# Two feed forwards: one plain fp32 product per output instead of two products of rounded parts

## What was changed

The activations stay whole in fp32 (`x_whole`, `h_whole`), and each output gets one fp32 product. The copies that rounded, the subtractions, and the `hi`/`lo` buffers and semaphores go. The codes of the first feed forward are read as fp32. The second feed forward reads its weights in `offsets`, where VectorE's transposes leave them; GpSimd's two copies go, and TensorE waits for the transposes (the up weights at the start, the down weights at the first down product). Its first four chunks are made in two parts of 128 rows, the first part as soon as its rows are there. The lags fall from 3 and 4 to 2 and 3.

```diff
-LAG0, LAG1 = 3, 4
+LAG0, LAG1 = 2, 3
...
-                    for part, ready in enumerate((z.xT_hi, z.xT_lo)):
-                        pe.wait_ge(ready, (1, TOT)[part])
...
+                    for t, ready in enumerate((z.first_kept, z.xT_kept)):
+                        pe.wait_ge(ready, 1)
                         for u in range(BUFS):
                             for k in range(KD):
-                                last = pe.matmul(bank[2 + u][:, 0:HALF], ups[0][:, k, u * P:(u + 1) * P], inputs[part][:, k, :],
-                                                 start=(k == part == 0), stop=(k == KD - 1 and part == 1))
+                                last = pe.matmul(bank[2 + u][:, t * P:(t + 1) * P], ups[0][:, k, u * P:(u + 1) * P],
+                                                 inputs[:, k, t * P:(t + 1) * P], start=(k == t == 0), stop=(k == KD - 1 and t == 1))
...
                             for k in range(KD):
-                                for part in range(2):
-                                    last = pe.matmul(to, weights[:, k, i * P:(i + 1) * P],
-                                                     inputs[part][:, k, half * HALF:(half + 1) * HALF],
...
+                                last = pe.matmul(to, weights[:, k, i * P:(i + 1) * P], inputs[:, k, half * HALF:(half + 1) * HALF],
+                                                 start=(m == k == 0), stop=(m == len(ups) - 1 and k == KD - 1))
...
-                    pe.wait_ge(z.h_ready, u - lag + 1)
+                    pe.wait_ge(z.h_whole, u - lag + 1)
+                    if halves == 1 and i == 0:
+                        pe.wait_ge(g.fp4_rounded, 2 * BACK_PARTS)
                     for t in range(2):
-                        for part in range(2):
...
+                        last = pe.matmul(to[:, t * D:(t + 1) * D], h_whole[:, (u - lag) % BUFS, t * P:(t + 1) * P], downs[:, i, :],
+                                         start=(halves == 2 and i == 0 and t == first), stop=(i == KI - 1 and t == end))
...
-            for m in range(2):
-                pool.wait_ge(g.fp4_rounded, BACK_PARTS * (m + 1))
-                pool.tensor_copy(w4_natural(m), offsets[m].rearrange("p n k -> p (n k)")).then_inc(g.fp4_ready, 1)
...
-                copy(hidden[:, u % BUFS, 0, :], h_whole[:, u % BUFS, :]).then_inc(z.h_hi, 1)
...
-                dve.tensor_tensor(hidden[:, u % BUFS, 1, :], h_whole[:, u % BUFS, :],
-                                  hidden[:, u % BUFS, 0, :].bitcast(F32), ALU.subtract).then_inc(z.h_ready, 1)
```

More of the change, by code:

```diff
@@ L180, in __init__ @@
         self.fp4_rounded = sem("fp4_rounded")
-        self.fp4_ready = sem("fp4_ready")
 class Mla(Norm):
@@ L225, in __init__ @@
         else:
-            self.first_hi = sem(stage + "_first_hi")
+            self.first_kept = sem(stage + "_first_kept")
         self.xs_T = sem(stage + "_xs_T")
-        self.xT_hi = sem(stage + "_xT_hi")
-        self.xT_lo = sem(stage + "_xT_lo")
+        self.xT_kept = sem(stage + "_xT_kept")
         self.h_in = sem(stage + "_h_in")
         self.h_whole = sem(stage + "_h_whole")
-        self.h_hi = sem(stage + "_h_hi")
-        self.h_ready = sem(stage + "_h_ready")
         self.h_used = sem(stage + "_h_used")
@@ L355, in build @@
         codes = [r.take([KD * I]) for _ in range(3)]
-        wg, wu = (codes[m].rearrange("p (k i) -> p k i", k=KD) for m in range(2))
-        wd = codes[2].rearrange("p (i d) -> p i d", i=KI)
+        wg, wu = (codes[m].bitcast(F32).rearrange("p (k i) -> p k i", k=KD) for m in range(2))
+        wd = codes[2].bitcast(F32).rearrange("p (i d) -> p i d", i=KI)
         pT_at = At(arena)
@@ L379, in build @@
         row_mask = view(arena, o_end, [T])
-        assert o_end + T <= a.at
+        x_whole = view(arena, o_end + T, [KD, T])
+        x_whole1 = x_whole[:, :, 0:TO]
+        assert o_end + T + KD * T <= a.at
         nmax, psum, weight, ssq, lnr, rms = (a.take([2, TT]) for _ in range(6))
@@ L386, in build @@
         f, r = At(arena), At(arena_r)
[L387 to L391, removed]
+        q_at = 2 * KD * T + 2 * KD * TO
         gate = f.take([BUFS, HALF])
@@ L396, in build @@
         offsets = [o.take([NB, BS]) for _ in range(2)]
+        w4_up = offsets[0].rearrange("p n k -> p (n k)").rearrange("p (k i) -> p k i", k=KD)
+        w4_down = offsets[1].rearrange("p n k -> p (n k)").rearrange("p (i d) -> p i d", i=KI)
         xoT = f.take([KD, TO])
@@ L412, in build @@
         k_stack, q_stack = r.take([HN, T]), r.take([H, TO])
-        r = At(arena_r, q_at)
-        x_parts1 = [r.take([KD, TO]) for _ in range(2)]
-        h_parts1 = r.take([BUFS, 2, TO])
         ctx1 = f.take([NG, TO])
@@ L420, in build @@
         assert f.at <= fp4_at
-        def w4_natural(m):
-            return (w4_up, w4_down)[m].rearrange("p a b -> p (a b)")
         def probs_of(hh, q):
@@ L581, in _ @@
                 fp4_scale(m)
-            pool.wait_ge(m2.k_spread, 2 * HG)
-            pool.wait_ge(m2.q_spread, 2 * HG)
-            for m in range(2):
-                pool.wait_ge(g.fp4_rounded, BACK_PARTS * (m + 1))
-                pool.tensor_copy(w4_natural(m), offsets[m].rearrange("p n k -> p (n k)")).then_inc(g.fp4_ready, 1)
         @block.tensor
@@ L804, in _, with ffn @@
             project(1, 3, range(EARLY, NP)).then_inc(z.proj_out, 1)
-            def ffn(z, halves, inputs, hidden, ups, downs, lag):
+            def ffn(z, halves, inputs, ups, downs, lag):
                 steps = halves * KI
                 if halves == 1:
-                    for part, ready in enumerate((z.xT_hi, z.xT_lo)):
-                        pe.wait_ge(ready, (1, TOT)[part])
-                        if part == 0:
-                            pe.wait_ge(z.first_hi, 1)
+                    for t, ready in enumerate((z.first_kept, z.xT_kept)):
+                        pe.wait_ge(ready, 1)
                         for u in range(BUFS):
                             for k in range(KD):
-                                last = pe.matmul(bank[2 + u][:, 0:HALF], ups[0][:, k, u * P:(u + 1) * P], inputs[part][:, k, :],
-                                                 start=(k == part == 0), stop=(k == KD - 1 and part == 1))
-                            if part:
+                                last = pe.matmul(bank[2 + u][:, t * P:(t + 1) * P], ups[0][:, k, u * P:(u + 1) * P],
+                                                 inputs[:, k, t * P:(t + 1) * P], start=(k == t == 0), stop=(k == KD - 1 and t == 1))
+                            if t:
                                 last.then_inc(z.h_in, 1)
@@ L826, in ffn @@
                         if i == 0:
-                            pe.wait_ge(z.xT_hi, half + 1)
-                            pe.wait_ge(z.xT_lo, half + 1)
+                            pe.wait_ge(z.xT_kept, half + 1)
                         if u >= BUFS:
@@ L835, in ffn @@
                             for k in range(KD):
-                                for part in range(2):
-                                    last = pe.matmul(to, weights[:, k, i * P:(i + 1) * P],
-                                                     inputs[part][:, k, half * HALF:(half + 1) * HALF],
-                                                     start=(m == k == part == 0), stop=(m == len(ups) - 1 and k == KD - 1 and part == 1))
+                                last = pe.matmul(to, weights[:, k, i * P:(i + 1) * P], inputs[:, k, half * HALF:(half + 1) * HALF],
+                                                 start=(m == k == 0), stop=(m == len(ups) - 1 and k == KD - 1))
                         last.then_inc(z.h_in, 1)
@@ L846, in ffn @@
                     half, i = divmod(u - lag, KI)
-                    pe.wait_ge(z.h_ready, u - lag + 1)
+                    pe.wait_ge(z.h_whole, u - lag + 1)
+                    if halves == 1 and i == 0:
+                        pe.wait_ge(g.fp4_rounded, 2 * BACK_PARTS)
                     for t in range(2):
-                        for part in range(2):
[L851 to L854, removed]
+                        to, first, end = (bank[6 + half], 0, 1) if halves == 2 else (bank[6 + t], t, t)
+                        last = pe.matmul(to[:, t * D:(t + 1) * D], h_whole[:, (u - lag) % BUFS, t * P:(t + 1) * P], downs[:, i, :],
+                                         start=(halves == 2 and i == 0 and t == first), stop=(i == KI - 1 and t == end))
                         if halves == 1 and i == KI - 1 and t == 0:
@@ L859, in _ @@
             pe.wait_ge(g.ints_cast, 3 * CAST_PARTS)
-            ffn(f1, 2, x_parts, h_parts, (wg, wu), wd, LAG0)
+            ffn(f1, 2, x_whole, (wg, wu), wd, LAG0)
             z = m2
@@ L1086, in _ @@
             keep_busy(BUSY[1])
-            pe.wait_ge(g.fp4_ready, 2)
-            ffn(f2, 1, x_parts1, h_parts1, (w4_up,), w4_down, LAG1)
+            pe.wait_ge(g.fp4_rounded, BACK_PARTS)
+            ffn(f2, 1, x_whole1, (w4_up,), w4_down, LAG1)
         @block.scalar
@@ L1218, in _, with inputs_whole @@
```

(26 more changed lines are left out.)

## The program it belongs to

```python
x = layernorm(x + mla(x))                 # x: (4, 512, 256)
# first feed forward: integer codes, I = 1024
g = x @ ((gate_w - 128) * gate_scale[:, None]).T
u = x @ ((up_w - 128) * up_scale[:, None]).T
x = layernorm(x + (silu(g) * u) @ ((down_w - 128) * down_scale[:, None]).T)
x = layernorm(x + mha(x))
# second feed forward: both weights rounded to MXFP4 in blocks of 32 (on the chip)
h = gelu(x @ fp4(up_kernel) + up_bias)    # 256 -> 1024
x = layernorm(x + h @ fp4(down_kernel) + down_bias)
```

## Where the time went without the edit

| | us |
|---|---|
| median of three runs | 242.63 (242.36 to 260.75) |
| profiled execution's own time | 241.79 |
| its span (slowest core) | 240.0 |
| spans of the eight cores | 237.7 to 240.0 |
| TensorE busy with products | 222.3 (93%) |
| VectorE busy | 178.4 (74%) |
| ScalarE busy | 134.8 (56%) |
| GpSimd busy | 118.1 (49%) |

### One profiled run, no edit

How to read it: one execution, slowest core, us unless ns; L and a number is a source line. 1 busy time by engine, 2 the same in 40 slices (tenths; PEclk the granted TensorE clock), 3 DMA queues, 4 the chain that set the end, 5 groups by cost and what they waited for, 6 DMA issues and landing times.

```text
span 240.0 us, 4436 instructions; the slowest of 8 cores (237.7 to 240.0 us)
## 1 busy us (share of the span) xinstructions
PE 222.3 (93%) x1534; PEld 164.1 (68%) x1534; DVE 178.4 (74%) x453; ACT 134.8 (56%) x391; POOL 118.1 (49%) x122
## 2 busy tenths in 40 slices
PE   7799996999999999999999999999997988897992
PEld 2467673677565666666667678999886776675781
DVE  0177799865976989898984966768775778958544
ACT  2164556365472819283746094666657578772493
POOL 0010137655794967767595001241059999993000
PEclk9999999999999999999999999999999799999997
DMA  6999926905050000007000000000000000000001
GB/s 156 197 318 345 341 107 194 333 3 175 3 176 0 3 1 1 0 0 283 25 0 4 0 1 3 0 3 0 0 3 0 0 4 0 3 1 3 0 0 45
DMA packets 5318, 16.38 MB, mean 68 GB/s; under 512 B 816, under 2 KB 1712, under 8 KB 4656
## 3 DMA queue, kind: packets, MB, share of 16 engines
q1 hardware_dynamic: 4720, 12.95, 16.9%
q0 software_dynamic: 432, 3.15, 4.0%
q10 hardware_dynamic: 144, 0.01, 0.1%
HBM read 15.84 MB, written 0.26 MB: 67 GB/s over the span
## 4 chain that ended last, share of the span: by engine, by line
PE 67%; DVE 14%; ACT 6%; DMA 4%; SPq 3%; issue 3%; POOL 1%; DVEq 0%; ACTq 0%
PE banks L679 12%; PE banks L712 8%; PE banks L694 7%; PE banks L837 7%; PE banks L852 5%; DMA late<-in_wqT 4%; PE banks L731 3%; DVE banks L1722 3%; ACT arena_r L1094 3%; PE banks L640 2%; PE banks L723 2%; PE banks L1022 2%; PE banks L892 1%; PE banks L654 1%; PE banks L658 1%
## 5 line engine op out<-in xcount | busy, mean ns | idle before, releaser
L519 POOL TENSOR_TENSOR arena<-arena 128x128 f32<-128x128 f32 (+1 forms) x64 | 47.7, 758 | 43.0 <-DVE arena L1482 42.4
L1094 ACT ACTIVATE arena<-banks 128x512 f32<-128x512 f32 (+3 forms) x68 | 29.3, 457 | 50.1 <-PE banks L694 36.4
L679 PE MATMUL banks<-arena 128*128 128x128 f32 (+3 forms) x128 | 44.2, 442 | 0.5 <-ACT arena L1094 0.5
L1170 ACT ACTIVATE arena<-banks,arena 128x128 f32<-128x128 f32 (+1 forms) x64 | 33.7, 533 | 9.4 <-DVE arena L1465 9.3
L1465 DVE TENSOR_REDUCE arena<-banks 128x1 f32<-128x128 f32 (+1 forms) x64 | 29.3, 481 | 10.6 <-PE banks L680 10.3
L551 POOL TENSOR_TENSOR late<-late,arena 128x2048 f32<-128x2048 f32 x6 | 25.5, 4256 | 9.1 <-DVE x_tok L1394 8.8
L694 PE MATMUL banks<-consts,arena 128*128 128x128 f32 x160 | 26.3, 280 | 2.1 <-POOL arena L519 1.1
L694 PEld LDWEIGHTS banks<-consts,arena 128*128 128x128 f32 x160 | 16.8, 141 | 14.3 <-issue 7.4
L679 PEld LDWEIGHTS banks<-arena 128*128 128x128 f32 x128 | 19.9, 191 | 2.3 <-issue 1.4
L511 POOL TENSOR_SCALAR arena_r<-arena_r 128x256 fp32r<-128x256 f32 x24 | 20.8, 882 | 0.1
L1473 DVE COPY arena<-banks 128x384 f32<-128x384 f32 (+1 forms) x32 | 19.3, 606 | 1.7 <-PE banks L694 1.6
(11 more groups left out here) (176 smaller groups left out, 449.0 us busy)
## 6 DMA issues: line engine op xcount, KB each, us to landing
late<-in_owT SPq DMA_DIRECT2D x4, 512.0 KB, 13.9
late<-in_wqT SPq DMA_DIRECT2D x4, 384.0 KB, 10.5
arena<-in_wkvT SPq DMA_DIRECT2D x2, 512.0 KB, 10.7
arena_r<-in_gate_codes POOLq DMA_DIRECT2D x1, 1024.0 KB, 7.3
arena_r<-in_up_codes POOLq DMA_DIRECT2D x1, 1024.0 KB, 9.7
arena_r<-in_down_codes POOLq DMA_DIRECT2D x1, 1024.0 KB, 12.2
late<-in_fp_up SPq DMA_DIRECT2D x1, 1024.0 KB, 4.9
late<-in_fp_down SPq DMA_DIRECT2D x1, 1024.0 KB, 5.0
```

The costliest lines, as they stand in the source:

```text
L519: pool.tensor_tensor(probs_q, probs_q, weight[:, hh, q:q + 1].broadcast_to([P, PROBS[q]]), ALU.mult)\
L679: pe.matmul(to[:, o:o + wide], qT[:, hh, q * P:(q + 1) * P], kT[:, hh, 0:wide], start=True, stop=False)
L1094: copy = lambda to, src, scale=1.0: act.activation(to, src, ACT.Copy, scale=scale)
L1170: act.activation(probs_of(hh, q), scores_bank[i][:, QOFF[q]:QOFF[q] + wide], ACT.Exp, bias=nmax[:, hh, q:q + 1], scale=1.0, accum_out=psum ...
```

## Expected

Both feed forwards were taken as bound by TensorE; 2.2 us from the first, 1.5 from the second and 0.3 from GpSimd's copies made 4.0 us, so 238.6 us, range 236.6 to 240.8.

## Timing with the edit

Slower: a run takes 9.9% more time than it did.

The changed kernel is slower: ratio of its time to that of the kernel before 1.0988, 95% interval 1.0701 to 1.1275. Some runs of either kernel are slower by several per cent and stay out of the ratio, which takes 264.84 and 268.06 us of the changed kernel against 242.36 and 242.63 us of the one before. The profiled execution took 264.84 us, its span on the slowest core is 263.0 us, and the eight cores span 259.4 to 263.0 us.

The account below looks back on a forecast made before the run.

Parts of the forecast that it names:

- the price of a plain product: Both feed forwards: one plain product (0.216 us) replaces two rounded ones (0.240), each pair giving back 0.024 us.
- The first feed forward's tail: End of first feed forward: from last up product to VectorE's sums, about 2.7 us in place of 3.2.
- The second feed forward: Second feed forward: 6.9 us in place of 8.4, 16 half-width products then 24 at 0.216; saves 1.5 us.
- the stalls at the start: Start of second feed forward: stalls for copy and subtraction go, gelu results there when wanted; no size of its own.
- GpSimd's missing copies: Attention between the feed forwards: GpSimd's two FP4 weight copies go, giving at most 0.3 us through VectorE.
- The way to a slower end: Plain products lower TensorE's clock in second feed forward, some 4 us of first; near 249.5 us (slower by over 2%: 0.04).

## Afterwards

### Why the prediction was wrong

It said 238.6 us, 4.0 us faster than before; the kernel became 9.9% slower.

The step that failed is the price of a plain product. The prediction divided a piece of the chain of waits, 2.16 us in 10 entries, and took the 0.216 us for one fp32 product of 256 columns, so that one plain product would replace two rounded ones of 0.120 us with 0.024 us to spare. The division was right, but an entry is an instruction and not a product: a plain fp32 product is issued as two instructions of 0.216 us. It costs 0.432 us, against 0.240 us for the pair of rounded ones, and each of the 96 products of the first feed forward lost 0.192 us in place of gaining 0.024. This is the main cause of the slowdown: 96 x 0.192 = 18.4 us, of which 17.4 us show in the first feed forward (25.03 to 42.43 us), and by the same doubling 5.2 us in the second (8.37 to 13.54 us), out of 23.0 us between the profiled spans. The missing 1.0 us is waiting that went: at these prices products and transposes fill 23.9 of the 25.03 us before and 42.35 of the 42.43 us after. With two rounded products per output in the first feed forward of the changed kernel (the low parts left out), and its waits and lag left as changed, that stretch took 24.76 us; with the change made in that feed forward alone the kernel took 1.068 of the time before, and in the second alone 1.024. The evidence stood in the page before: the plain fp32 projection at L731 has 32 products in its loops and 64 instructions in the trace, while L837, which makes the rounded up products, has 144 of each.

The rule that the Trainium skill has for this, on the page "FP8 and Floating Point Precision", section "TensorE Precision Notes", is "True FP32: 4 passes through PE array". The trace is in line with it but does not show the passes: a plain product took 0.432 us at 256 columns, four times 0.108 us and 3.6 times the 0.120 us of a rounded one, and it stands there as two instructions; no run here shows what is inside one.

The first feed forward's tail. The prediction had the time from the last up product to VectorE's sums shrink from 3.2 to 2.7 us, since the copy and the subtraction of the last chunk leave it. With rounded products and no cut it was 2.7 us (172.42 to 175.16), so the step holds for them. In the changed kernel it stayed 3.1 us, because eight plain instructions of the two down steps (1.73 us), four transposes (0.44) and four more instructions (0.86) outlast the other engines. The other engines' saving cannot shorten a tail that TensorE fills.

The second feed forward. The prediction saw 6.9 us in place of 8.4: 16 products of half the columns for 1.75 us, then 24 at 0.216. The 16 took 3.57 us and the 24 take 10.4, both twice the forecast, for the same reason. The stretch is 13.54 us, as the last of the 24 (0.432 us) still runs when the statistics begin; the prediction counted one product too many here, a slip of 0.2 us at its price. That the stalls at the start would go came true: before, the 62 rounded products ahead of the statistics fill 7.4 of 8.37 us, and now TensorE is busy for 13.54 of 13.54. These 0.9 us are less than the products cost.

The attention between, where the prediction gave at most 0.3 us to GpSimd's missing copies, was 0.29 us shorter in the profiled pair, but not by the copies. The stretch can be compared on all cores, from VectorE's sums to the start of the last product ahead of the second feed forward, where the granted clock is the same. On the cores with 0.97 it took 53.7 to 53.9 us before and 53.4 to 53.6 us in the changed kernel. With the second feed forward alone changed (no copies) it took 53.7 to 54.0 us, and with the first alone (copies kept) 53.3 to 53.5 us. So the gain comes with the change of the first feed forward; by what path stays open, and that its size met the forecast is luck.

The way to a slower end that the prediction named, a drop of TensorE's granted clock, did not happen: the clock is 1.00 in both feed forwards. Shorter lags were no cause either: with them put back the changed kernel took 1.0966 of the time before, and its first feed forward 42.42 us.

### What to carry to other kernels

Before a product is priced from a profile, divide the time by the products in the source, and compare the trace's instruction count with that number; where the trace has two instructions per product, the product costs two spacings. Where two fp32r products of parts can carry the precision, as in the kernel before, which cuts the activations and takes the weights whole in fp32r, they beat one plain fp32 product: 0.240 against 0.432 us at 256 columns. Work taken from engines that TensorE does not wait for is worth little: the cutting of the first feed forward kept ScalarE busy for 4.9 us and VectorE for 5.7 us (15.96 against 11.09 and 19.16 against 13.46), and taking it away from rounded products, together with one step of lag, was worth 0.27 us.

### What the runs showed of the hardware

- One plain fp32 product of 256 columns is two instructions with a spacing of 0.216 us each, and one of 128 columns is two of 0.112 us. It was 0.216 us with the weights in `arena_r` (first feed forward) and with the weights in the `offsets` block (second).
- An fp32 transpose of 128 columns is a single instruction (8 in the program for the first feed forward's stretch, 8 in the trace) of 0.110 us (four in 0.44 us), half of the 2 x 0.112 us of a product of the same type and size.
- An fp32r product of 256 columns is a single instruction with a spacing of 0.120 us, each with its own weight load, whose record lasts 0.192 us; records follow each other faster than they last, those of loads too. So the page's mean durations (286 and 379 ns) hide both the spacing and the doubling: by them a plain instruction looks 1.3 times as long as a rounded one, where a plain product costs 3.6 times a single rounded product (0.432 against 0.120 us).
